# Layer-two attention: Wk^T Wq applied to the context in place of projected queries

## The edit

With WQK = Wk^T Wq, formed once on TensorE (function `weights`), the kernel computes KP = WQK^T applied to the context, 128 features instead of 32, with the bias Wq^T bk. Scores are then KP against the transposed normalised x, with no query projection. The part of the score that comes from bq depends on the context row alone: VectorE forms it (`key_bias`), and it enters as ScalarE's bias in the tanh, which is now four instructions a group, one a tile. The context arrives transposed from DRAM (`ctxT`), in a second load beside the untransposed one, which the key bias still reads. In the expert loop of the second chunk the statistics are split over two steps, normalisation comes a step later, and the step numbers are new. In the stream, keys, values and key bias have new places in the period.

```diff
         W1E = RT5[:, 0:2048].rearrange("p (e n) -> p e n", e=E1)
         W2E = RT5[:, 2048:4096].rearrange("p (e n) -> p e n", e=E1)
         LW = RT5[:, 4096:5120]
-        WQT, WKT, WVT1, GW1 = LW[:, 0:32], LW[:, 32:64], LW[:, 64:192], LW[:, 192:208]
+        WVT1, GW1 = LW[:, 64:192], LW[:, 192:208]
         B2E = LW[0:E1, 208:336]
+        WQK, WQB = LW[:, 336:464], LW[:, 464:465]
+        KROW, KONE = LW[0:NC_CTX, 465:593], LW[0:NC_CTX, 593:594]
+        QKN = LW[0:QK, 594:594 + 2 * D + 1 + NC_CTX]
+        WQN, WKN, BKN, BQB = QKN[:, 0:D], QKN[:, D:2 * D], QKN[:, 2 * D:2 * D + 1], QKN[:, 2 * D + 1:2 * D + 1 + NC_CTX]
         RBC = RW_[:, :].rearrange("p (e n) -> p e n", e=E1)
         GBUF = [Yf[:, 1024 * i:1024 * (i + 1)] for i in range(4)]
         CG = AW[0:NC_CTX, 0:512].rearrange("p (t n) -> p t n", t=G)
         CT = AW[:, 512:512 + G * NC_CTX]
-        KP = AW[0:QK, 1024:1024 + G * NC_CTX]
+        KP = AW[:, 1024:1024 + G * NC_CTX]
+        KB = AW[0:NC_CTX, 1344:1344 + G]
         VP = AW[0:NC_CTX, 1536:2048].rearrange("p (t n) -> p t n", t=G)
-        QP = AW[0:QK, 2048:2560]
+        KTMP = AW[0:NC_CTX, 2048:2560]
         ZS = AW[0:NC_CTX, 2560:3072]
...
-        EARLY_A, EARLY_R, EARLY_Z = (13, 33), 26, (12, 27, 38)
+        EARLY_W, EARLY_A, EARLY_R, EARLY_Z = 13, (16, 35), 28, (12, 29, 45)
 
         def layer2_act(act):
             def xT(a):
                 act.wait_ge(n_t, a + 1)
                 nc.scalar.activation(XTL, bank(abank(a)), ACT.Copy).then_inc(n_te, 1)
 
-            def ctxT(a):
-                act.wait_ge(n_ct, a + 1)
-                nc.scalar.activation(CT, bank(7)[:, 0:G * NC_CTX], ACT.Copy).then_inc(n_cte, 1)
-
-            def q(a):
-                act.wait_ge(n_q, a + 1)
-                nc.scalar.activation(QP, bank(abank(a), 1, 0, QK), ACT.Identity,
-                                     bias=VEC[0:QK, V_BQ:V_BQ + 1]).then_inc(n_qe, 1)
+            def weights():
+                act.wait_ge(n_w, 1)
+                nc.scalar.activation(LW[:, 336:465], bank(7)[:, 0:D + 1], ACT.Copy)
+                nc.scalar.activation(LW[0:NC_CTX, 465:594], bank(7, 1, 0, NC_CTX)[:, D + 1:2 * D + 2],
+                                     ACT.Copy).then_inc(n_we, 1)
 
             def k(a):
                 act.wait_ge(n_k, a + 1)
-                nc.scalar.activation(KP, bank(7, 1, 0, QK)[:, 0:G * NC_CTX], ACT.Identity,
-                                     bias=VEC[0:QK, V_BK:V_BK + 1]).then_inc(n_kpe, 1)
+                if a == 0:
+                    act.wait_ge(n_we, 1)
+                nc.scalar.activation(KP, bank(7)[:, 0:G * NC_CTX], ACT.Identity, bias=WQB).then_inc(n_kpe, 1)
 
             def scores(a):
                 act.wait_ge(n_s, a + 1)
-                nc.scalar.activation(ZS, bank(abank(a), 1, 0, NC_CTX), ACT.Tanh,
-                                     scale=0.5 / math.sqrt(QK)).then_inc(n_se, 1)
+                act.wait_ge(n_kb, a + 1)
+                for t in range(G):
+                    ins = nc.scalar.activation(ZS[:, t * P:(t + 1) * P],
+                                               bank(abank(a), 1, 0, NC_CTX)[:, t * P:(t + 1) * P], ACT.Tanh,
+                                               scale=0.5 / math.sqrt(QK), bias=KB[:, t:t + 1])
+                ins.then_inc(n_se, 1)
 
...
                     if i == s:
                         xT(a)
                     if i == s + 1:
-                        q(a)
-                    if i == s + 2:
-                        ctxT(a)
-                    if i == s + 3:
                         k(a)
-                    if i == s + 6:
+                    if i == s + 4:
                         scores(a)
+                if i == EARLY_W:
+                    weights()
...
+            def key_bias(a):
+                dve.wait_ge(l_cg, a * 16 + 16)
+                if a == 0:
+                    dve.wait_ge(n_we, 1)
+                S.step(v.tensor_tensor(t3(KTMP), CG[:, :, :], KROW.unsqueeze(1).to_broadcast([NC_CTX, G, D]), ALU.mult))
+                S.step(v.tensor_reduce(KB, t3(KTMP), AX_X, ALU.add))
+                v.tensor_scalar(KB, KB, KONE, 0.5 / math.sqrt(QK), ALU.add, ALU.mult).then_inc(n_kb, 1)
 
...
             def early(i):
                 for a, s in enumerate(EARLY_Z):
                     if i == s:
-                        stats(slots(a), False)
+                        stats(slots(a), False, 0)
+                    if i == s + 1:
+                        stats(slots(a), False, 1)
+                    if i == s + 2:
                         z(a)
                 for a, s in enumerate(EARLY_A):
+                    if i == s + 1:
+                        key_bias(a)
+                    if i == s + 2:
+                        values(a)
                     if i == s + 5:
-                        values(a)
+                        sigmoid(a)
                     if i == s + 7:
-                        sigmoid(a)
+                        x(a)
+                    if i == s + 8:
+                        stats(slots(a), True, 0)
                     if i == s + 9:
-                        x(a)
+                        stats(slots(a), True, 1)
                     if i == s + 10:
-                        stats(slots(a), True, 0)
...
@@ -607,8 +621,10 @@
                             z(a)
                         if e == 3 and has_r and p:
                             affine(r)
+                        if e == 4 and has_a:
+                            values(a)
                         if e == 5 and has_a:
-                            values(a)
+                            key_bias(a)
                         if e == 9:
                             if has_a:
                                 sigmoid(a)
...
@@ -638,28 +654,27 @@
                 pe.wait_ge(n_z, a + 1)
                 if a:
                     pe.wait_ge(n_rte, max(a - 1, 1))
+                else:
+                    pe.wait_ge(n_we, 1)
                 for t in range(G):
                     ins = nc.tensor.transpose(PS[:, abank(a), t * P:(t + 1) * P], ZT[:, t * D:(t + 1) * D], ID)
                 ins.then_inc(n_t, 1)
 
-            def ctxT(a):
-                pe.wait_ge(l_cg, a * 16 + 16)
-                if a:
+            def weights():
+                pe.wait_ge(ld_l, 16 * 12)
+                pe.wait_ge(r_x, NGR)
+                mm(bank(7)[:, 0:D], WKN, WQN, start=True, stop=True)
+                mm(bank(7)[:, D:D + 1], WQN, BKN, start=True, stop=True)
+                mm(bank(7, 1, 0, NC_CTX)[:, D + 1:2 * D + 2], BQB, QKN[:, D:2 * D + 1], start=True,
+                   stop=True).then_inc(n_w, 1)
+
+            def k(a):
+                pe.wait_ge(l_ct, a * 16 + 16)
+                if a < 2:
+                    pe.wait_ge(n_te, a + 1)
+                else:
                     pe.wait_ge(n_x, a)
-                if a < 2:
-                    pe.wait_ge(n_qe, a + 1)
-                for t in range(G):
-                    ins = nc.tensor.transpose(PS[:, 7, t * NC_CTX:(t + 1) * NC_CTX], CG[:, t, :],
-                                              ID[0:NC_CTX, 0:NC_CTX])
-                ins.then_inc(n_ct, 1)
-
-            def q(a):
-                pe.wait_ge(n_te, a + 1)
-                mm(bank(abank(a), 1, 0, QK), WQT, XTL, start=True, stop=True).then_inc(n_q, 1)
-
-            def k(a):
-                pe.wait_ge(n_cte, a + 1)
-                mm(bank(7, 1, 0, QK)[:, 0:G * NC_CTX], WKT, CT, start=True, stop=True).then_inc(n_k, 1)
+                mm(bank(7)[:, 0:G * NC_CTX], WQK, CT, start=True, stop=True).then_inc(n_k, 1)
 
             def v(a):
                 pe.wait_ge(n_kpe, a + 1)
@@ -669,12 +684,13 @@
                 ins.then_inc(n_kv, 1)
 
             def scores(a):
-                pe.wait_ge(n_qe, a + 1)
+                pe.wait_ge(n_te, a + 1)
+                pe.wait_ge(n_kpe, a + 1)
                 if a < 2:
                     pe.wait_ge(n_vpe, a + 1)
                 for t in range(G):
                     ins = mm(PS[0:NC_CTX, abank(a), t * P:(t + 1) * P], KP[:, t * NC_CTX:(t + 1) * NC_CTX],
-                             QP[:, t * P:(t + 1) * P], start=True, stop=True)
+                             XTL[:, t * P:(t + 1) * P], start=True, stop=True)
                 ins.then_inc(n_s, 1)
 
...
@@ -728,22 +744,18 @@
                 mm(bank(4 + g % 2), W2E[:, e, :], SX[k % 4], start=False, stop=(e == E1 - 1)).then_inc(l_y, 1)
 
             def early(i):
-                if i == EARLY_A[0]:
-                    pe.wait_ge(ld_l, 16 * 13)
+                if i == EARLY_W:
+                    weights()
                 for a, s in enumerate(EARLY_A):
                     if i == s:
                         xT(a)
                     if i == s + 1:
-                        q(a)
+                        k(a)
                     if i == s + 2:
-                        ctxT(a)
-                    if i == s + 3:
-                        k(a)
+                        v(a)
                     if i == s + 4:
```

(70 more changed lines are left out.)

## The computation

```python
# x = x + tanh(g) * attention(layernorm(x), ctx_1024)
def _L1_xattn_ref(q, k, v, Wq, bq, Wk, bk, Wv, bv):      # Wq, Wk: 32 x 128, Wv: 128 x 128
    qp = jnp.einsum('bsd,ed->bse', q, Wq) + bq
    kp = jnp.einsum('bsd,ed->bse', k, Wk) + bk
    vp = jnp.einsum('bsd,ed->bse', v, Wv) + bv
    z = jax.nn.sigmoid(jnp.einsum('bqe,bke->bqk', qp, kp) / sqrt(32))
    return jnp.einsum('bqk,bkd->bqd', z, vp)
```

## Where the time went without the edit

| what | value |
|---|---|
| time, median of 3 runs | 1180.41 us (1175.01 to 1181.0) |
| span of the profiled execution | 1179.7 us |
| TensorE busy, matmul | 1072.7 us, 91% |
| VectorE busy | 848.0 us, 72% |
| ScalarE busy | 630.7 us, 53% |
| GpSimd busy | 509.3 us, 43% |
| chain that ended last | TensorE 70%, VectorE 21%, issue 4%, ScalarE 4% |

### Its profile

How to read it: one execution, slowest core, us unless ns; L and a number is a source line. 1 busy time by engine, 2 the same in 40 slices (tenths; PEclk the granted TensorE clock), 3 DMA queues, 4 the chain that set the end, 5 groups by cost and what they waited for, 6 DMA issues and landing times.

```text
span 1179.7 us, 20216 instructions
## 1 busy us (share of the span) xinstructions
PE 1072.7 (91%) x6233; PEld 748.6 (63%) x6233; DVE 848.0 (72%) x2842; ACT 630.7 (53%) x1078; POOL 509.3 (43%) x520
## 2 busy tenths in 40 slices
PE   4999998875899998969999969899899999999998
PEld 2556665653566665669988959889784445444443
DVE  4988887777798886687854526678574888888643
ACT  2555664523556664435544425445336667776775
POOL 0000000000677776016777777777525777771000
PEclk9999999978899999979999979899888999999999
DMA  9999200000111113226666756566544543554331
GB/s 272 315 284 326 87 1 1 1 1 1 38 50 52 52 52 88 56 81 217 220 188 213 225 176 211 176 198 191 162 149 166 198 156 123 183 205 162 121 151 53
DMA packets 104414, 165.21 MB, mean 140 GB/s; under 512 B 13423, under 2 KB 63063, under 8 KB 99673
## 3 DMA queue, kind: packets, MB, share of 16 engines
q1 hardware_dynamic: 87806, 130.39, 33.7%
q0 software_dynamic: 16512, 33.59, 9.7%
HBM read 94.46 MB, written 69.47 MB: 139 GB/s over the span
## 4 chain that ended last, share of the span: by engine, by line
PE 70%; DVE 21%; issue 4%; ACT 4%; DMA 1%; SPq 0%; DVEq 0%; ACTq 0%
PE PS L1993 9%; PE PS L2012 7%; PE PS L728 6%; PE PS L718 6%; PE PS L1837 5%; PE PS L1827 4%; PE PS L1804 4%; PE PS L1820 4%; PE PS L1799 4%; PE PS L1985 3%; PE PS L2002 3%; PE PS L1812 2%; PE PS L1897 2%; DVE sb_A L551 2%; PE PS L1890 2%
## 5 line engine op out<-in xcount | busy, mean ns | idle before, releaser
L964 POOL DMA_INDIRECT sorted_rows<-sb_XR,sb_POS x256 | 250.4, 978 | 438.4 <-PE PS L1812 299.8
L983 POOL DMA_INDIRECT sb_Y<-sorted_out,sb_POS x256 | 256.4, 1002 | 117.5 <-issue 67.8
L1993 PE MATMUL PS<-sb_WGU,sb_A 128*128 x768 | 137.6, 324 | 0.0
L728 PE MATMUL PS<-sb_A,sb_RT 128*128 128x512 f32 x256 | 131.8, 599 | 3.6 <-DVE sb_A L551 3.4
L1696 DVE TENSOR_TENSOR sb_A<-PS,sb_A 128x512 f32<-128x512 f32 x96 | 66.3, 690 | 94.8 <-PE PS L2012 94.3
L551 DVE SCALAR_TENSOR_TENSOR sb_A<-sb_A,sb_RW 128x512 f32<-128x512 f32 x124 | 84.9, 689 | 62.2 <-ACT sb_A L400 61.5
L1993 PEld LDWEIGHTS PS<-sb_WGU,sb_A 128*128 128x128 f32 x768 | 121.6, 198 | 0.0
L718 PE MATMUL PS<-sb_WGU,sb_RT 128*128 128x512 f32 x224 | 115.7, 598 | 0.0
L2012 PE MATMUL PS<-sb_RW,sb_A 88*128 x768 | 106.3, 283 | 9.1 <-DVE sb_A L1696 8.9
L394 ACT ACTIVATE sb_A<-PS,sb_A 128x512 f32<-128x512 f32 x128 | 87.4, 683 | 49.0 <-PE PS L718 47.9
L2012 PEld LDWEIGHTS PS<-sb_RW,sb_A 88*128 88x128 f32 x768 | 100.4, 198 | 12.0 <-issue 12.0
(11 more groups left out here) (325 smaller groups left out, 1947.6 us busy)
## 6 DMA issues: line engine op xcount, KB each, us to landing
sb_RW<-routing SPq DMA_DIRECT2D x31, 1024.0 KB, 5.3
sorted_rows<-sb_RT SPq DMA_DIRECT2D x2, 12288.0 KB, 77.6
sb_A<-sorted_rows SPq DMA_DIRECT2D x96, 256.0 KB
sorted_out<-sb_A SPq DMA_DIRECT2D x96, 256.0 KB
sb_WGU<-in_wgu SPq DMA_DIRECT2D x1, 5664.0 KB, 60.6
sorted_rows<-sb_XR,sb_POS POOLq DMA_INDIRECT x256
sb_Y<-sorted_out,sb_POS POOLq DMA_INDIRECT x256
sb_RW<-in_wd SPq DMA_DIRECT2D x1, 2816.0 KB
```

Source lines behind the costliest of these rows:

```text
L728: mm(bank(4 + g % 2), W2E[:, e, :], SX[k % 4], start=False, stop=(e == E1 - 1)).then_inc(l_y, 1)
L964: pool.indirect_dma_start(out=xs[c], in_=XR[:, t, :], in_offset=None, out_offset=bass.IndirectOffsetOnAxis(ap=POS[:, b * TOPK + k:b * TOPK ...
L983: pool.indirect_dma_start(out=GBUF[r][:, k * D:(k + 1) * D], out_offset=None, in_=ys[c], in_offset=bass.IndirectOffsetOnAxis(ap=POS[:, b * ...
L1993: ins = mm(gu_bank[i % 2][:, t, 0:1 + 2 * EI], EXT[i % 2][:, t * P:(t + 1) * P], WGU[:, e[t], :], start=True, stop=True)
```

## Expected

TensorE time was taken as kernel time in layer two's stream. Terms -9.2 - 3.1 - 7 + 1.3 + 1 = -17 us took 1180.4 to 1163.4 us, range 1154 to 1174.

## On the chip

Faster: a run takes 1.3% less time than it did.

The changed kernel takes 1164.65 us (median of 4 runs, 1163.05 to 1164.85), the kernel before 1180.7 us (4 runs, 1175.01 to 1184.04): a ratio of 0.9866, with a 95% interval of 0.9843 to 0.989. Run again later, beside other kernels, the same program took 1167.01 us against 1181.31 us, ratio 0.9876 (0.9849 to 0.9903).

A forecast was written before the change was run, and what follows sets the result against it.

The forecast's parts named there:

- The stream, forecast 8.2 us shorter: Layer two's stream of eight groups: 9.2 us of TensorE work removed from six groups, 1 us charged for the key bias.
- The step that failed: In layer two's stream, TensorE, busy 49.25 of 50 us at full clock, was taken to set kernel time.
- The key bias, charged 1 us for 11 us of VectorE work: Two VectorE passes, about 1.4 us a group; little expected to reach TensorE, which has two steps of lead in the stream.
- The strong rival: VectorE, near full while gathered rows are added, passes on its whole 11 us; slower by over 0.5% had chance 0.04.
- removed products of the two early groups: Query projection and context transposes of two groups run inside the last chunk of routed experts: 3.1 us less.
- spreading the statistics over more steps: Last chunk's expert loop: splitting bursts of statistics with normalisation removes TensorE stalls and some slow clock; 7 us, least certain term.
- one-off products of the weights: Three added products, formed once, estimated to cost 1.3 us.
- the wait of 4.1 us: First TensorE stop behind a VectorE burst in the expert loop, clock 0.83; spreading should remove most of it.
- that of 5.2 us: Second TensorE stop behind a VectorE burst in the expert loop, clock 0.74; spreading should remove part of it.
- The way to slower, 1188 us: VectorE passes on 11 us, early stalls move and lengthen by 8 us; slower by over 0.5% had chance 0.04.

## Afterwards

### Why the time came out as forecast, and why the sum behind it did not

The forecast was 1163.4 us, 17 us less than before; the time was 1164.65 us, 16 us less, and 14.3 us less when both were timed again (1167.01 against 1181.31 us). The main cause of the gain is the second chunk's expert loop, which fell from 189.0 to 172.5 us; the stream of layer two behind it, from which about half of the forecast gain was to come, gave nothing (290.9 us before, 292.4 us after, 290.0 us in a repeat). Two errors of nearly the same size met; that the total came out right was luck.

- **The stream, forecast 8.2 us shorter, measured between 0.9 us shorter and 1.5 us longer.** The forecast took off 9.2 us for the query projection and the transposes of the context in six groups, and charged 1 us for the key bias. The step that failed is that in the stream TensorE's time is the kernel's time. It holds only as far as the next limit, and that lay within a few microseconds. In the first five of its nine periods the stream also sums rows that GpSimd gathers, 128 transfers one behind the other. In the kernel before they took 172.7 us in a stretch of 181 us, in the changed kernel 175.7 of 184 us. Left with half of these gathers, the kernel before kept its time (1179.37 against 1179.05 us), and the changed kernel fell to 1153.54 us; the difference of their streams was then 9.4 us. So the products did go, and the gather took the time back: VectorE, which had not waited for a transfer, waited 8.8 us for gathered rows, and TensorE 8.5 us in place of 3.4 for VectorE.
- **Who set the gather's speed.** It was not the waits that tie the gather to TensorE's steps: without them it took 175.7 us, as with them. Each transfer held GpSimd for 1.07 us on average with 0.305 us between two, with no longer gap in all 128.
- **The key bias, charged 1 us for 11 us of VectorE work.** The strong rival, that VectorE passes its whole work on, falls: with the gather halved the streams differed by 9.4 us with the key bias in place. The size of the charge is neither confirmed nor refuted. With the key bias left out of the stream, the stream was 2 to 4 us shorter, but the kernel's time was the same share of the kernel before (0.9868 against 0.9866 and 0.9876), and two traces of one kernel differ by 2.4 us there.
- **The loop, forecast 8.8 us shorter, measured 16.5.** The forecast was 3.1 us for the removed products of the two early groups and 7 us for spreading the statistics over more steps, less 1.3 us for the one-off products of the weights. Spreading is worth 5.1 us when put into the kernel before and 5.2 us when taken out of the changed one. The products of two groups less the one-off products (which took 0.8 us) are worth 3.2 us at equal steps. The missing term is the third, 8.2 us: without a query projection and a context transpose the chain of an early group is two steps shorter. With new arithmetic and the old chain the loop took 180.7 us, with the shorter chain 172.5. Of this, 3.6 us lie in the last steps, where the statistics of one group no longer fall on those of another; the rest lies earlier and was not taken apart. The forecast priced the removed products by their busy time alone and counted no steps. Each of these figures compares single traces, and the changed loop alone moved from 171.9 to 174.3 us. In whole time the shorter chain gave 4.9 us (1171.91 against 1167.01 us).
- **The clock was under-counted within that.** In the loop, apart from its two ends, the kernel before ran at the lower clock (1.2 GHz) for 20.4 us, behind waits of TensorE; spread, and with new products on the old steps, for 10.2 us; the changed kernel for none in two traces. The clock was 0.83 at the wait of 4.1 us and 0.74 at that of 5.2 us, both 1.00 after. The Trainium skill (TensorE: Matmul & The Clock Gate, What's actually happening) says that the clock falls to 1.2 GHz after idle time. By that rule, the trace agrees at these two waits. But one wait of 2.7 to 2.9 us, in the middle of the changed loop, is in all seven traces that have this loop, and in three of them the lower clock followed for 6.8 us, in one for 3.4, in three not at all. That gives the price: the three loops with 6.8 us took 173.8 to 174.3 us, the three without took 171.9 to 172.5, though their whole time at the lower clock differs by only 5 us. Before and after the change it differs by 20 us (35.4 against 15.5 us, the two ends of the loop counted), and at that rate these are worth some 7 of the 16.5 us, an estimate from these traces; it overlaps with the terms above and is not a fourth beside them.
- **The way to slower, 1188 us, was priced from stalls that move and lengthen.** No run came near it with the steps of the change. With all eight key biases formed in the loop, though, the loop grew to 180.1 us, so its mechanism, VectorE work that delays TensorE in a stage where VectorE seems half idle, is real.

What remains open is why GpSimd's time for a transfer differs. In the stream of the changed kernel 88 of the 128 transfers held it for less than 1 us (median of all 0.944) and 40 for 1.04 to 2.39 us. The Trainium skill (GPSIMD Engine Reference, Specifications) states that GpSimd shares its SBUF interfaces with VectorE and contends with instructions of two SBUF inputs. The traces lean that way: VectorE was in an elementwise instruction on two inputs from SBUF, the on-chip memory, for 74% of the time of the long transfers and 49% of that of the short ones. In the expert loop, where such instructions fill a quarter of the time, the first chunk's 128 transfers took 0.96 us on average. In the stream the mean was 1.047 us in the kernel before, 1.054 without the key bias, 1.063 and 1.071 in the changed kernel, 1.087 with its sums of gathered rows at later steps, and 1.030 with the same later sums in the kernel before, which does not fit. No run changed VectorE's two-input work alone, so this is not shown.

A version with the sums of the gathered rows one to four steps later (at steps 14 to 79 in place of 10 to 77) and without the waits that tie the gather to TensorE's steps took 1159.33 us where the changed kernel took 1167.01 us. The same later sums on the kernel before did nothing (1181.55 against 1181.31 us), since there TensorE was the limit.

### What to carry to other kernels

Before counting removed work as removed time, find the second limit of the stage: here an engine at 43% of the span was full, 172.7 of 181 us, in the one stretch that mattered, and it took back some 9 us. In an interleaved loop price a removed operation by the steps that it takes out of a chain as well as by its busy time, and look at which bunches of work can then part; here the shorter chain was worth 4.9 us of the kernel's time and 8.2 us of the loop in the traces, against 3.2 us for the products themselves. When a gain hits a gather or a load, move its consumer later before trying to make either faster: one to four steps gave 3 to 6 us of the stream.

### What the hardware showed that was not expected

An indirect gather of one row for each of 128 partitions held GpSimd for 0.94 us at best and 1.07 us on average in the changed kernel's stream, and the next began 0.305 us behind it. This repeats at 1.37 us with the pace and without it, so 128 of them took 175.7 us, though they move only 8 MB. VectorE's idle time in a TensorE-bound loop was not free: in steps of 2.97 us with VectorE 71% busy (21.34 of 30 us), 1.6 us more of VectorE work in each of three steps in a row stretched them to 4.50, 3.65 and 3.08 us, and TensorE's waits for VectorE's output multiplication over the loop's first 57 us went from 0.3 to 3.9 us. And the same wait of TensorE, 2.7 to 2.9 us long, was followed by a lower granted clock in four of seven traces and by none in the other three, which moved the loop by 2 us.
